# Gated delta layer: mix and gates with values in rows, the per-token factor applied to the projections in the next quad, one straight program

## The diff under test

The mix product swaps its operands, so that the output has values in partitions and tokens in columns, and the gates are computed in that layout. The output then needs no transposes: ScalarE squares it from PSUM, VectorE multiplies output, norm weight and gate in one instruction, and the result is the projection's stationary operand. q's norm is no longer applied to the output; it enters as q's squared norm times eps. The root per token and head (`orsd`) is worked out in the next quad: column sums by matmuls with ones on four column tiles, a copy, four small matmuls that turn the sums, and one root. It is applied to the projections: each head is projected by itself (`out(0)` to `out(7)`, two sequences each), and VectorE adds it to x with the factor, sixteen additions per quad in place of four. The GpSimd gate product is gone. The four groups are written out as one straight program with no loop and no barrier between them; the last quad prepares no next one, and ends with its own projections.

```diff
-        def body(block, g):
...
+                def sums(Q):
+                    pe.wait_ge(s.o_squared, GB * (Q + 1))
+                    pe.wait_ge(s.ss_sd, Q + 2 if Q + 1 < QUADS else Q + 1)
+                    for j in range(GB):
+                        last = pe.matmul(bank[2][BLOCKS[j], :], C["ones"][:, 0:S], Z[:, j, :], start=True, stop=True,
+                                         tile_position=(0, S * j))
+                    last.then_inc(s.sums_ready, 1)
...
+                def turn_sums(Q):
+                    pe.wait_ge(s.sums_copied, Q + 1)
+                    for h in range(H):
+                        last = pe.matmul(bank[2][:, h * GB:(h + 1) * GB], osq[:, h * P:(h + 1) * P],
+                                         ident.rearrange("p (j i) -> p j i", j=GB)[:, :, 0], start=True, stop=True)
+                    last.then_inc(s.sums_turned, 1)
...
+                def project(Q, m):
+                    h = m // 2
+                    if m == 0:
+                        pe.wait_ge(s.o_gated, GB * (Q + 1))
+                        pe.wait_ge(s.pad_ready, T * min(Q + 2, QUADS))
+                    if m >= 2:
+                        pe.wait_ge(s.x_done, SYS * Q + 2 * (m - 1))
+                    for i in range(2):
+                        j = 2 * (m % 2) + i
+                        last = pe.matmul(bank[m % 2][:, i * D:(i + 1) * D], sg[:, h, j * P:(j + 1) * P],
+                                         wo[:, 4 * (Q % 4) + h, :], start=True, stop=True)
+                    last.then_inc(s.out_ready, 1)
...
                     def decays():
-                        if quad:
-                            pe.wait_ge(s.oT_ready, n4)
-                            pe.wait_ge(s.o_taken, n4)
+                        if Q:
+                            pe.wait_ge(s.o_gated, GB * Q)
...
-                            last = pe.matmul(bank[O_BANK[j]][:, o], M[:, j, o], Z[:, j, o], start=True, stop=True)
+                            last = pe.matmul(bank[O_BANK[j]][:, o], Z[:, j, o], M[:, j, o], start=True, stop=True)
...
-                    y(1), tile(2, 0), x(1), tile(2, 1), gate(0, 0)
...
-                    y(2), gate(0, 1), x(2), gate(1, 0), gate(1, 1), turn_v()
-                    y(3), tile(3, 0), x(3), tile(3, 1), gate(2, 0)
-                    y(4), gate(2, 1), x(4), gate(3, 0), gate(3, 1)
-                    y_pairs(), tile(4, 0), x_pairs(), tile(4, 1), tile(5, 0)
-                    y_halves(), tile(5, 1), pe_squares(pe, quad, 0), x_halves(), pe_squares(pe, quad, 1)
-                    z(0), z(1), z(2), pe_squares(pe, quad, 2), z(3)
-                    mix(0), mix(1), pe_squares(pe, quad, 3), mix(2), mix(3), pe_squares(pe, quad, 4)
-                    turn_out(0), turn_out(1), project(0), turn_out(2), project(1), turn_out(3), project(2), project(3)
+                    decays(), key_key(), pe_squares(pe, Q, 4)
+                    key_query(0), key_query(1)
+                    if Q:
+                        sums(Q - 1)
+                    key_query(2), key_query(3)
+                    if Q:
+                        turn_sums(Q - 1)
+                    out(0), out(1), out(2), out(3)
+                    y(1), out(4), out(5), x(1), out(6), out(7)
...
+                    gate(0, 0), x(2, lambda: gate(0, 1))
...
+                    tile(0, 0), tile(0, 1), turn_v()
+                    y(3), tile(1, 0), x(3, lambda: tile(1, 1))
...
+                    gate(1, 0), gate(1, 1)
+                    y(4), gate(2, 0), x(4, lambda: gate(2, 1)), tile(2, 0), tile(2, 1)
+                    y_pairs(), gate(3, 0), x_pairs(), gate(3, 1), tile(3, 0), tile(3, 1)
+                    y_halves(), tile(4, 0), squares(0), x_halves(), tile(4, 1), tile(5, 0), tile(5, 1)
+                    z(0), z(1), squares(1), z(2), z(3)
+                    squares(2), mix(0), mix(1), mix(2), squares(3), mix(3)
...
+                        dve.scalar_tensor_tensor(core.x[:, g + j, :], bank[m % 2][:, i * D:(i + 1) * D],
+                                                 orsd[:, j, m // 2:m // 2 + 1], core.x[:, g + j, :], ALU.mult,
+                                                 ALU.add).then_inc(s.x_done, 1)
...
+                    def gated(j):
+                        dve.wait_ge(s.o_squared, GB * Q + j + 1)
+                        dve.scalar_tensor_tensor(gates(j), heads(bank[O_BANK[j]][:, :]), W["norm_w"], gates(j), ALU.mult,
+                                                 ALU.mult).then_inc(s.o_gated, 1)
...
+                    dve_factors(dve, Q)
...
+                    key_weights(0), key_weights(1)
+                    if Q:
+                        variance(Q - 1)
+                    key_weights(2), key_weights(3)
+                    if Q:
+                        inverse_root(Q - 1)
+                    adds(0, 1)
...
+                    invert(0), adds(2), weights(0), adds(3), weights(1), weights(2), weights(3)
+                    update(1), invert(1), adds(4, 5, 6, 7)
...
+                    whole(0), whole(1), conv(3), conv(4)
+                    gated(0), gated(1), gated(2), gated(3), conv(5)
...
-                    take(0), conv(5), take(1), reduce(0), take(2), scale(0), reduce(1), take(3)
-                    scale(1), reduce(2), scale(2), reduce(3), scale(3)
```

More of the change, by code:

```diff
@@ L2311, in _ @@
[L2311 to L2342, removed]
-        def body(block, g):
[L2345 to L2351, removed]
+                        pe_cum(pe, 0)
@@ new lines, in _ @@
+                for c in range(4):
+                    pe_squares(pe, 0, c)
+                def sums(Q):
[5 more added lines that the diff above has]
+                    last.then_inc(s.sums_ready, 1)
@@ L2352, in gate @@
+                for Q in range(QUADS):
+                    quad, gi, ahead = Q % 4, Q // 4, Q + 1 < QUADS
+                    turns = quad == 3 and ahead
+                    def gate(h, i):
                         if i == 0:
-                            if j < 2:
-                                pe.wait_ge(s.m_ready, n4 + j + 2)
-                            else:
-                                pe.wait_ge(s.gate_done, n4 + j - 1)
-                        last = pe.matmul(bank[G_BANK[j % 2]][:, :], xnT[:, i, j * P:(j + 1) * P],
-                                         wg[:, i, quad * BANK:(quad + 1) * BANK], start=(i == 0), stop=(i == KC - 1))
+                            if h < 2:
+                                pe.wait_ge(s.m_ready, GB * Q + h + 2)
+                            else:
+                                pe.wait_ge(s.gate_done, GB * Q + h - 1)
+                        at = quad * BANK + h * P
+                        last = pe.matmul(bank[G_BANK[h % 2]][:, :], wg[:, i, at:at + P], xb[:, gi % 2, i, :],
+                                         start=(i == 0), stop=(i == KC - 1))
@@ new lines, in _ @@
+                    gate(1, 0), gate(1, 1)
[4 more added lines that the diff above has]
+                    squares(2), mix(0), mix(1), mix(2), squares(3), mix(3)
+                last = QUADS - 1
+                sums(last), turn_sums(last)
@@ L2534, in _ @@
+                for m in range(8):
+                    project(last, m)
             @block.vector
             def _(dve):
-                for quad in range(4):
-                    n4, e, last_quad = quad * GB, (quad + 1) % 2, quad == 3
-                    def conv(c):
-                        dve_conv(dve, quad, c)
-                    for j in range(GB):
-                        dve.wait_ge(s.gb_ready, n4 + j + 1)
-                        if quad:
-                            dve.wait_ge(s.oT_turned, n4 - GB + j + 1)
+                dve_bg(dve, 0)
@@ new lines, in _, with variance @@
+                dve_conv(dve, 0, 0)
+                dve_logs(dve, 0)
+                dve_conv(dve, 0, 1)
+                dve_cum(dve, 0)
+                for c in range(2, T):
+                    dve_conv(dve, 0, c)
+                def variance(Q):
+                    dve.wait_ge(s.sums_turned, Q + 1)
+                    dve.wait_ge(s.factors_ready, 2 * (Q + 1))
+                    dve.scalar_tensor_tensor(
+                        osum[:, :, :], bank[2][:, 0:GB * H].rearrange("p (h j) -> p j h", h=H), 1.0 / P,
+                        eq[:, Q % 2, :, :], ALU.mult, ALU.add).then_inc(s.o_var, 1)
@@ new lines, in _, with adds, exponent @@
+                for Q in range(QUADS):
+                    quad, gi, e, ahead = Q % 4, Q // 4, Q % 2, Q + 1 < QUADS
+                    turns = quad == 3 and ahead
+                    def conv(c):
+                        if ahead:
+                            dve_conv(dve, Q + 1, c)
+                    def adds(*which):
+                        if Q:
+                            for m in which:
+                                add(Q - 1, m)
+                    def exponent(j):
+                        dve.wait_ge(s.gb_ready, GB * Q + j + 1)
@@ new lines, in _ @@
+                    dve.wait_ge(s.diag_ready, Q * 4 + 4)
```

(101 more changed lines are left out.)

399 lines of the change are left out of this document (178 added, 221 removed).

## What the kernel has to compute

```python
x = x + _L3_attn_ref(_layernorm(x, axis=-1), ...)

def _L3_attn_ref(hidden_states, qkv_w, g_w, b_w, gk_w, conv_w, out_norm_w, o_w):
    ...
    qkv = _causal_dwconv_silu(x @ qkv_w.T, conv_w)
    ...
    q = _l2norm(q) * DK ** (-0.5)
    k = _l2norm(k)
    g_log = jax.nn.log_sigmoid(x @ gk_w.T) / NORMALIZER
    alpha = jnp.exp(g_log)
    beta = jax.nn.sigmoid(x @ b_w.T)
    def step(Sstate, inp):
        q_t, k_t, v_t, a_t, b_t = inp
        Sstate = Sstate * a_t[..., None, None]
        v_pred = jnp.einsum('bhk,bhkv->bhv', k_t, Sstate)
        delta = (v_t - v_pred) * b_t[..., None]
        Sstate = Sstate + jnp.einsum('bhk,bhv->bhkv', k_t, delta)
        o_t = jnp.einsum('bhk,bhkv->bhv', q_t, Sstate)
        return (Sstate, o_t)
    ...
    g = (x @ g_w.T).reshape(B, S, H, DV)
    o = o * jax.lax.rsqrt(jnp.mean(o * o, axis=-1, keepdims=True) + EPS) * out_norm_w
    o = o * jax.nn.silu(g)
    return o.reshape(B, S, H * DV) @ o_w.T
```

## The kernel as it stood

| | |
|---|---|
| measured, median of three | 4616.33 us (4613.07 to 4624.05) |
| the profiled execution's own time | 4620.55 us |
| its span | 4618.8 us |
| TensorE matmul busy, whole span | 3680.3 us (80%) |
| VectorE | 2652.9 us (57%) |
| ScalarE | 1704.4 us (37%) |
| GpSimd | 871.2 us (19%) |

### Its profile

One profiled execution on the slowest core, in us unless ns is written; L12 is line 12 of the kernel. 1 busy time (PEld: TensorE's weight loads), 2 busy tenths in 40 slices (PEclk: granted clock), 3 DMA queues, 4 the chain that ended last, 5 costly groups with the idle time before them and its releaser, 6 DMA issues. The chain is left out here.

```text
span 4618.8 us, 88681 instructions
## 1 busy us (share of the span) xinstructions
PE 3680.3 (80%) x37028; PEld 2373.6 (51%) x37028; DVE 2652.9 (57%) x5282; ACT 1704.4 (37%) x2916; POOL 871.2 (19%) x791
## 2 busy tenths in 40 slices
PE   7867877877887777598888888888887587878887
PEld 4533444453455443355565566566565354545555
DVE  5766755673355455513665565665565576766754
ACT  4433333442233333123343343343343344444432
POOL 2300000000144433000212212122121032332310
PEclk9967888988988877798988988988998698989988
DMA  1000000100100000101000000000001100000000
GB/s 58 2 31 12 0 12 0 38 21 21 55 0 0 13 14 0 65 0 42 3 2 3 3 2 3 3 2 3 3 2 60 45 1 0 0 0 0 0 0 18
DMA packets 15590, 62.08 MB, mean 13 GB/s; under 512 B 544, under 2 KB 11296, under 8 KB 13600
## 3 DMA queue, kind: packets, MB, share of 16 engines
q1 hardware_dynamic: 15264, 57.40, 3.3%
HBM read 55.30 MB, written 2.10 MB: 12 GB/s over the span
## 5 line engine op out<-in xcount | busy, mean ns | idle before, releaser
L2905 PE MATMUL bank<-l_xnT,weights_odd 128*128 128x512 f32 x512 | 249.2, 635 | 15.8 <-ACT l_qk_heads L3029 8.5
L2990 POOL TENSOR_TENSOR l_halves_swapped<-l_halves_swapped,constants 128x512 f32<-128x512 f32 x128 | 147.7, 1154 | 398.6 <-ACT l_halves_swapped L3022 398.6
L2677 ACT COPY l_off_diag_y_then_z<-bank 128x512 f32<-128x512 f32 x80 | 46.9, 586 | 373.3 <-PE bank L2410 309.2
L2905 PEld LDWEIGHTS bank<-l_xnT,weights_odd 128*128 128x128 f32 x512 | 100.4, 203 | 138.5 <-issue 106.3
L2578 DVE TENSOR_TENSOR l_invT_blocks<-l_invT_blocks,bank 128x512 f32<-128x512 f32 x64 | 44.0, 688 | 216.7 <-PE bank L2421 216.7
L2282 DVE SCALAR_TENSOR_TENSOR l_q_heads<-l_conv_in,weights_odd,l_q_heads 128x512 f32<-128x512 f32 x204 | 164.2, 805 | 7.2
L2202 PE MATMUL bank<-l_xnT,weights_odd 128*128 128x512 f32 x288 | 156.3, 653 | 0.0
L2508 PE MATMUL bank<-weights_odd,weights_even 128*128 128x256 f32 x512 | 148.3, 446 | 7.4 <-ACT weights_even L2723 6.2
L2421 PE MATMUL bank<-l_invT_blocks,l_off_diag_y_then_z 32*32 32x32 f32 x8192 | 96.8, 196 | 61.9 <-issue 61.7
L2421 PEld LDWEIGHTS bank<-l_invT_blocks,l_off_diag_y_then_z 32*32 32x32 f32 x8192 | 83.3, 108 | 122.1 <-issue 80.5
L2655 POOL TENSOR_TENSOR l_aT_then_gated<-l_mix_then_o,weights_even 128x512 f32<-128x512 f32 x64 | 83.2, 1310 | 331.1 <-DVE l_mix_then_o L2594 331.1
(11 more groups left out here) (490 smaller groups left out, 9469.9 us busy)
## 6 DMA issues: line engine op xcount, KB each, us to landing
weights_odd<-in_weights_dram SPq DMA_DIRECT2D x1, 7314.0 KB, 20.4
weights_odd<-in_weights_dram SPq DMA_DIRECT2D x1, 7248.5 KB, 20.3
weights_even<-in_weights_dram SPq DMA_DIRECT2D x1, 4618.0 KB, 14.3
weights_even<-in_weights_dram SPq DMA_DIRECT2D x1, 4608.0 KB, 14.0
weights_odd<-in_ctx_dram SPq DMA_DIRECT2D x2, 2048.0 KB, 11.9
weights_even<-in_weights_dram SPq DMA_DIRECT2D x1, 3468.0 KB, 10.9
weights_even<-in_weights_dram SPq DMA_DIRECT2D x1, 3072.0 KB, 10.3
weights_odd<-in_weights_dram SPq DMA_DIRECT2D x1, 2132.0 KB, 7.9
```

The costliest lines, as they stand in the source:

```text
L2905: last = pe.matmul(out, a, b, start=(k == 0), stop=(k == KC - 1))
L2990: pool.tensor_tensor(by_seq(sw[:, n % 2, :]), by_seq(sw[:, n % 2, :]), table("rope128_sin"), ALU.mult).then_inc(s.rot_sin, 1)
```

## Timing with the edit

The edit cost 0.95% of the run time.

The changed kernel takes 4666.68 us (median of four runs, 4657.0 to 4669.04), against 4620.19 us for the kernel before in the runs beside it: ratio 1.0095, 95% interval 1.0082 to 1.0109, so 46 us slower.

The account below looks back on a forecast made before the run. No engine's busy time sets the pace; each quad is a chain crossing engines. Ten us less per quad, 160 over sixteen, plus 20 for the loop: about 180 less, with caution 172, so 4444 us, range 4385 to 4515.

Parts of the forecast that it names:

- The tail: From a quad's first mix to the next quad's decays, 23.2 us: about 8 us stays, which takes off 15 us.
- The head: From a quad's decays to the first level of the inverse, 12.6 us: gets 4 us longer.
- The straight program: Between groups: drops what a group holds beyond its four quads, about 5 us each, so 20 us.
- The middle: From the inverse's first level to the first mix, 49.9 us: additions mostly fall into waits; plus 1 us together.
- The rival: All moved work lands on the inverse's chain: 22 us against 15 saved, about 4708 us; chance of slower 0.04.

## Afterwards

### Why the prediction was wrong

The prediction was 4444 us, with 4385 to 4515 as its range, at 0.94 for faster. The kernel took 4666.68 us, 46 us more than before. Taken step by step:

**The tail: right, and too modest.** The step was that the part of a quad from the first mix product to the next quad's decays falls from 23 us to about 8, since row sums, roots, scaling and transposes leave it. It fell to 6.2 us in every quad, where the mean before, with the loop's barriers in it, was 25.3.

**The head: right.** The step was 4 us more ahead of the first level of the inverse, for sums, root, factors and first additions. It measured 3.8 (13.0 to 16.8). The column sums are a small part of it: eight records in about 1.1 us.

**The straight program: right.** The step was 5 us a group for the loop. In the kernel before, the three quads that end a group with another behind it had tails of 31.4, 29.4 and 31.7 us where the others had about 24, so about 7 us each; in the straight program no tail is longer than the others.

**The middle: this is the step that failed.** The prediction said that the additions mostly fall into waits and that the other levels lose fillers, and booked "plus 1 us together" for everything between the first level and the first mix. Summed over the steps, the middle went from 48.6 to 67.8 us, 19.2 more, which alone eats the tail's 19.1 and leaves the head's 3.8 as loss: 3.9 us a quad. The estimate goes by VectorE's load and TensorE's fillers and does not follow what ScalarE's queue waits for. The change does the projections of the next quad, in six tiles, and their convolutions on VectorE later, the first four convolutions by one step of the inverse. ScalarE kept the Silu and Square of the first two tiles ahead of the PSUM copies that the fourth level and the pairs wait for. Before the change their input came in time and TensorE waited for neither copy. Now, at the pairs, the Silu waited 2.38 us for its convolution, the copy of 0.57 us waited behind the Silu and the Square, and TensorE waited 2.63 us for the copy. The Silu and Square of the third tile, which had stood behind the copies at the halves, were moved ahead of them: the Square waited 2.79 us for column sums that stand in TensorE's own order, and TensorE waited 1.48 us for the copies behind that Square.

**The main cause of the measured outcome** is this order on ScalarE: activations whose input now comes later stand ahead of the copies that the inverse waits for. With only the Silu and Square of three tiles put behind the copies of the chain, every instruction kept, the changed kernel took 4488.9 us: 178 us less than as it was changed, 3.0% less than the kernel before, and inside the predicted range. The quad went from 90.8 to 79.4 us, and the stretch from the pairs to z from 25.7 to 15.5 (12.6, 5.4 and 7.7 to 7.0, 3.9 and 4.7).

That this kernel lands in the range does not make the sum right. Its middle is 56.0 us, still 7.4 more than before where 1 was booked, of which level 1, with the additions and projections, has 3.8. The tail and the loop, which gave more than was booked, make up for part of that: the kernel is 135 us below the one before in the runs beside it, where 172 was forecast.

**Why it cost more than the waits.** The named waits, 1.4 us at the fourth level, 2.6 at the pairs and 1.5 at the halves, sum to 5.5 us a quad, or about 82 us over the fifteen quads that prepare a next one; the order was worth 178. The rest is, as the traces have it, TensorE's clock, in the changed kernel's trace granted at 0.72 of full speed over the pairs stretch and at 0.57 from the halves' second product to z, against 1.00 in both with the copies first. The second product of the halves, the 64x64 blocks that end the inverse, took 3.53 us instead of 2.08 there, and the six tile matmuls behind it 4.56 instead of 2.84. With the pairs' copy alone put first the kernel took 4574.5 us, and the halves behind their own wait kept the lower clock; with the halves' copies alone put first it took 4586.1, and the pairs kept it. So each of these two waits brought its own slow stretch. The Trainium skill's page "TensorE: Matmul & The Clock Gate", section "What's actually happening", has two clock levels, 1.2 and 2.4 GHz, the lower one for an engine that has been idle; the trace shows the same two levels, and here the lower one came behind waits of 2.63 and 1.48 us, with matmuls on either side.

**The rival: a part, not the cause.** The prediction's strongest way to the slower side was that additions and projections land on the inverse's chain. They do cost: level 1 grew by 4.2 us a quad, and with ScalarE's order mended it is still 3.8 above the kernel before. But moving the last two projections and their additions one level later left the time at 4671.5 us, since level 2 took what level 1 gave (11.0 to 7.4, and 8.4 to 12.3, the latter in part because the transposes for the next group moved along), and the kernel with the mended order is faster than the one before with all of this still in its chain. Part of level 1's growth is the clock as well: over that level of the quads shown it was 0.71 after the change, 0.76 before it and 0.83 with ScalarE's order mended. The tile matmuls newly laid between the second half product and z are a smaller part: taken out of that gap they gave 37 us, and the kernel took 4630.0.

**What stays open.** No run puts the convolutions back by a step and leaves ScalarE's order as it is, so what the later convolutions and the unchanged order each contribute at the first two tiles is read from the traces and the change. The split of the 178 us between idle time and clock is read from the traces, not measured by a kernel with one and not the other. The cost of the head's new work, and that of the additions in the chain, was not isolated with ScalarE's order mended.

### What to carry to other kernels

When a schedule is rewritten, read the queue of every engine that serves the chain, the lightly loaded ones above all: for each copy that the chain waits for, ask what stands ahead of it, what that in turn waits for, and whether that now comes later. An order that was harmless can start to cost when another engine's work moves. ScalarE was busy for 36% of the span here, and three activation pairs in front of 0.6 us copies turned a gain of 3% into a loss of 1%. A short wait of TensorE also has to be priced with the matmuls behind it, whose clock shows it: look at the granted clock by stretch, not by group.

### What the runs showed of the hardware

At the pairs and at the halves, waits of 2.6 and 1.5 us on TensorE were followed by stretches at the lower clock that were longer than the waits: behind 1.48 us of wait, the halves' second product and the six matmuls of the next quad's tiles behind it took 8.1 us (3.53 and 4.56) where they take 4.9 (2.08 and 2.84) without it. In the quad shown the pairs stretch stood at 0.72, the stretch between at 1.00 and the one before z at 0.57, so the clock fell, rose and fell again within these 26 us. Not every such wait was followed by a slow stretch: behind 1.39 us at the fourth level of the same quad the clock stayed at 1.00. And the kernel before has a wait of 2.56 us ahead of level 1 in the quad shown, with the clock at 0.76 over that level.

ScalarE ran its queue strictly in order: a copy whose operand had been ready for about 3 us started only at 2577.05 us, as the second of the two activations ahead of it, a Square of 0.63 us from 2576.51, came to its end. The Trainium skill's page "TensorE: Matmul & The Clock Gate", section "Architectural detail: the array is 16× 32×32, not 1× 128×128", states that ScalarE's and VectorE's queues are strictly first in, first out; the trace agrees.
